# Gathers of a graph kernel: from a loop with carried waits to straight-line code with constant waits

### What does this kernel compute?

```python
x = _layernorm(x + _L0_gnn_ref(x, edge_index, conv_w, ...))          # x1
W = jnp.einsum('rb,bio->rio', w_comp, bases)
msg = x[edge_src] * edge_norm[:, None]                               # rows of x1 gathered by edge
seg = edge_type * N + edge_dst
agg = jax.ops.segment_sum(msg, seg, num_segments=R * N).reshape(R, N, -1)
x = _layernorm(x + jnp.einsum('rni,rio->no', agg, W))
```

### What was edited?

GpSimd's part of the relational layer is written out: every gather of all 17 chunks is an instruction of its own, and the waits on the indices and on TensorE's finished batches are against constants. The addition at the head of each batch and the semaphore `s_pch` that it raised are gone. The wait for the stored x1 stands once, ahead of all. Which batch a gather waits for is as before, and so are the buffers and the indices.

```diff
             with pool.If(covered == 1):
-                def gathers(c, first, count=TPB):
-                    for g in range(sum(1 for a in GB if a < count)):
-                        pool.wait_ge(s_idx, 3 * c + g + 1)
-                        pool.wait_ge(s_x1d, 16 * NUB)
-
-                        for j in range(GB[g], min(count, GB[g + 1])):
-                            q = j // BT
-                            if j % BT == 0:
-                                if not first or q:
-                                    pool.wait_ge(s_pch, c * TB + q)
-                                if not first or q > AHEAD:
-                                    pool.wait_ge(s_mu, c * TB + (q - AHEAD))
-                                nc.gpsimd.tensor_tensor(fst[:, 12:13], epst[:, 0:1], epst[:, 0:1], ALU.add).then_inc(s_pch, 1)
-                            nc.gpsimd.indirect_dma_start(out=gat[:, j, :], out_offset=None, in_=x1_d,
-                                                         in_offset=bass.IndirectOffsetOnAxis(ap=idxg[:, j:j + 1], axis=0)).then_inc(s_g[j // BT], 16)
-                gathers(0, True)
-                with pool.Fori(1, NCHK - 1) as c:
-                    gathers(c, False)
-                gathers(NCHK - 1, False, count=LTILES)
+                pool.wait_ge(s_x1d, 16 * NUB)
+                for c in range(NCHK):
+                    for j in range(TPB if c < NCHK - 1 else LTILES):
+                        if j in GB:
+                            pool.wait_ge(s_idx, 3 * c + GB.index(j) + 1)
+                        if j % BT == 0 and c * TB + j // BT > AHEAD:
+                            pool.wait_ge(s_mu, c * TB + j // BT - AHEAD)
+                        nc.gpsimd.indirect_dma_start(out=gat[:, j, :], out_offset=None, in_=x1_d,
+                                                     in_offset=bass.IndirectOffsetOnAxis(ap=idxg[:, j:j + 1], axis=0)).then_inc(s_g[j // BT], 16)
             with pool.Else():
```

### What did one profiled run look like?

One profiled execution on the slowest core, in us unless ns is written; L12 is line 12 of the kernel. 1 busy time (PEld: TensorE's weight loads), 2 busy tenths in 40 slices (PEclk: granted clock), 3 DMA queues, 4 the chain that ended last, 5 costly groups with the idle time before them and its releaser, 6 DMA issues.

```text
span 1282.8 us, 22522 instructions
## 1 busy us (share of the span) xinstructions
PE 1099.6 (86%) x7214; PEld 883.1 (69%) x7214; DVE 836.4 (65%) x1950; ACT 621.0 (48%) x1554; POOL 621.0 (48%) x803
## 2 busy tenths in 40 slices
PE   2346899999999999947988998889998998899886
PEld 1245555567445644747878887888888888888876
DVE  3669899995366456665565666566666665676553
ACT  2158888885100300055555655555555555655540
POOL 3234000000310000018778777787787777877874
PEclk9566999999999999978999999999999999999998
DMA  5180000001100101032222211221222122222221
GB/s 142 42 251 11 1 2 1 1 2 50 26 9 1 51 1 49 3 97 63 54 54 56 55 52 53 54 54 53 54 54 54 52 54 53 54 53 55 53 55 39
DMA packets 45727, 61.62 MB, mean 48 GB/s; under 512 B 15786, under 2 KB 33687, under 8 KB 45028
## 3 DMA queue, kind: packets, MB, share of 16 engines
q0 software_dynamic: 18768, 38.73, 11.5%
q1 hardware_dynamic: 26900, 22.10, 6.3%
HBM read 49.09 MB, written 6.89 MB: 44 GB/s over the span
## 4 chain that ended last, share of the span: by engine, by line
POOL 32%; PE 32%; issue 17%; DVE 10%; DMA 5%; ACT 2%; POOLq 1%; DVEq 1%; ACTq 0%
POOL arena L749 28%; PE ps L1387 19%; DVE arena L1027 6%; PE ps L1504 4%; POOL arena L748 2%; DMA arena<-x_scratch,arena 2%; PE ps L1518 2%; PE ps L1376 2%; PE ps L1485 2%; PE ps L1524 2%; PE ps L1403 1%; ACT arena L809 1%; DVE arena L1001 1%; DMA dinv_col<-dinv_scratch 1%; ACT arena L807 1%
## 5 line engine op out<-in xcount | busy, mean ns | idle before, releaser
L749 POOL DMA_INDIRECT arena<-x_scratch,arena x548 | 519.7, 948 | 139.4 <-issue 127.2
L1504 PE MATMUL ps<-hT,arena 128*128 128x192 f32 (+8 forms) x1492 | 298.9, 315 | 73.4 <-DMA arena<-x_scratch,arena 70.1
L1387 PE MATMUL ps<-arena,u 125*128 125x480 fp8e5 (+1 forms) x1575 | 360.3, 353 | 0.8 <-ACT arena L809 0.8
L1504 PEld LDWEIGHTS ps<-hT,arena 128*128 128x128 f32 x1492 | 242.4, 199 | 107.3 <-issue 61.3
L1220 DVE SCALAR_TENSOR_TENSOR u<-ps,arena 128x200 f32<-128x200 f32 x512 | 182.3, 419 | 151.2 <-PE ps L1518 151.2
L887 ACT COPY arena<-ps 125x400 f32<-125x400 f32 x256 | 124.2, 486 | 309.6 <-PE ps L1518 309.6
L1518 PE MATMUL ps<-u,dinv_all 128*125 128x200 f32 x1024 | 228.5, 346 | 10.2 <-ACT dinv_all L879 10.2
L1524 PE MATMUL ps<-arena 125*128 125x256 f32 x800 | 232.0, 379 | 0.0
L1387 PEld LDWEIGHTS ps<-arena,u 125*128 125x128 bf16 x1575 | 151.1, 97 | 104.2 <-ACT arena L809 1.0
L1518 PEld LDWEIGHTS ps<-u,dinv_all 128*125 128x125 f32 x1024 | 184.8, 194 | 22.4 <-issue 12.8
L1208 DVE SCALAR_TENSOR_TENSOR hT<-ps,arena 128x192 f32<-128x192 f32 x548 | 190.8, 408 | 10.1 <-DVE arena L1265 3.3
(11 more groups left out here) (169 smaller groups left out, 738.0 us busy)
## 6 DMA issues: line engine op xcount, KB each, us to landing
arena<-x_scratch,arena POOLq DMA_INDIRECT x548, 2.5
arena<-hT SPq DMA_DIRECT2D x3, 1562.5 KB, 7.1
arena<-in_x_dram SPq DMA_DIRECT2D x2, 1562.5 KB
edge_scratch<-arena SPq DMA_DIRECT2D x5, 403.0 KB, 8.4
dinv_all<-dinv_scratch SPq DMA_DIRECT2D x1, 1562.5 KB, 15.9
h_scratch<-hT SPq DMA_DIRECT2D x1, 1562.5 KB, 8.3
x_scratch<-arena SPq DMA_DIRECT2D x6, 250.0 KB
arena<-edge_scratch SPq DMA_DIRECT2D x4, 274.0 KB, 10.9
```

The lines of the kernel that those rows point to most:

```text
L749: nc.gpsimd.indirect_dma_start(out=gat[:, j, :], out_offset=None, in_=x1_d, in_offset=bass.IndirectOffsetOnAxis(ap=idxg[:, j:j + 1], axis= ...
L1387: return T.matmul(ps[:, agg_bank(l, c), 0:CW[c]], u[0:BLK, s, k, :], region[:, s, 0:CW[c]], start=(first and s == 0 and k == 0), stop=(end ...
L1504: last = T.matmul(o, gat[:, j, :], mov[:, q % MS, j % BT, :, a - LO[j]:b - LO[j]], start=False, stop=False, skip_group_check=True)
```

### What were the times without the change?

| | |
|---|---|
| median of 3 runs | 1285.15 us (1284.86 to 1285.36) |
| the profiled execution | 1284.75 us, span 1282.8 us |
| mean granted TensorE clock | 0.943 |
| busy in the span | TensorE 86%, VectorE 65%, ScalarE 48%, GpSimd 48% |
| the chain that ended last, by engine | POOL 32%, PE 32%, issue 17%, DVE 10%, DMA 5% |
| its costliest line | POOL L749 (the gathers), 28% |

### Did it help?

Run time went down by 1.2%.

| | before | after |
|---|---|---|
| median | 1285.26 us (1284.86 to 1285.62) | 1269.95 us (1267.67 to 1270.5) |
| profiled execution | 1284.75 us, span 1282.8 us | 1270.5 us, span 1268.7 us |
| mean granted TensorE clock | 0.943 | 0.942 |

The kernel after takes 0.9875 of the time before (95% interval 0.9863 to 0.9887): 15.3 us less by the medians, and 14.1 us less by the two profiled spans.

The account below looks back on a forecast made before the run. It took GpSimd's issue rate as the bound: 699.8 us of gathers and additions against 687.7 us without additions, 12.1 us gained, about 1 us taken off, so 1285.15 - 11 = 1274 us, between 1270 and 1283 us.

Parts of the forecast that it names:

- GpSimd's issue rate sets the time: Relational layer: GpSimd never rests, issuing 548 gathers of 0.948 us and 183 additions; TensorE held a gather only five times, 1.5 us.
- an addition does not cost its 0.205 us: Head of each batch on GpSimd: the addition sits mostly in a gap that exists anyway; starts 1.32 us apart against 1.25.
- The size of the saving at a boundary: Between batches on GpSimd: about 0.07 us back at each; by the sums 699.8 us against 687.7 us, 12.1 us.
- The 1 us taken off: Batch boundaries: the remaining wait for TensorE may cost a little and TensorE may not follow everywhere; about 1 us less gain.
- The way to the other side: GpSimd halts for fresh straight-line instructions, 1 us for each of 16 chunks: 4 us lost, 1289 us; chance of slower 0.09.

### Why was the prediction right in its mechanism and short in its size?

The main cause of the measured gain: GpSimd's row of 548 gathers sets the time of the relational layer, and each of the 183 additions, with the semaphore wait that goes with it, made that row about 0.08 us longer. Without them the row shrank by 14.8 us, from 698.2 to 683.4 us between the starts of its first and last gather, and the kernel got 15.3 us faster by the medians. Put back alone into the straight-line code, the additions and their semaphore brought the whole time back: 1283.63 us against 1283.93 us of the kernel before, run beside it, a ratio of 0.9996 (0.9986 to 1.0005). With the loop kept, the additions cut from 183 to 50 and GpSimd free to run up to seven batches ahead of TensorE in place of four, the kernel took 1273.07 us, 10.9 us less; with an addition ahead of every one of the 548 gathers it took 1314.3 us.

Point by point:

- **That GpSimd's issue rate sets the time: right.** In each of these kernels the end moved with the number of additions, by 0.082 to 0.084 us for each one by the times. TensorE, which was busy for 86% of the span and looks like the limit on the page, followed both ways: its matmuls waited 70.1 us for gathered rows before, 65.6 us without additions and 91.6 us with 548 of them.
- **That an addition does not cost its 0.205 us, because most of it falls into a gap: right.** Between two gathers there is an idle gap of 0.30 us in any case. With an addition in it the gap becomes about 0.37 us, so that the two start 1.32 us apart in place of 1.25 us: the addition begins about 0.02 us after the gather, takes 0.20 us, and 0.15 us follow.
- **The size of the saving at a boundary: too small, and this is the step that failed.** The forecast compared 699.8 us for the gathers and additions of the kernel before with 548 gathers at 1.255 us each, 687.7 us, and so came to 12.1 us; the row measured 14.8 us less. It gives no row for the 1.255 us, which is the mean of the two spacings inside a batch of the kernel before, 1.26 and 1.25 us. The first of them is lengthened by the addition as well: the gather right behind an addition takes 0.96 us in place of 0.944 us. So an addition's price was counted across its own gap alone, and not in the gather behind it. Undisturbed gathers follow each other at 683.4 / 547 = 1.249 us, as the last pair of a batch, 1.25 us apart, had shown before the change. With 1.249 us the same sum is 699.8 - 548 x 1.249 = 15.3 us. That this is just the difference of the medians is in part chance: the row got 14.8 us shorter and the profiled span 14.1 us.
- **The 1 us taken off because the batch's wait for TensorE stays and TensorE may not follow everywhere: wrong.** A batch boundary with its wait for TensorE now takes the same 1.25 us as any other pair, and no two gathers of the kernel after start more than 1.30 us apart. The rows that seem to show GpSimd waiting for TensorE (2.0 us in 7 cases before, 6.4 us in 21 cases after) come to 0.3 us each, the ordinary gap; the forecast read such gaps, 1.5 us in five cases, as TensorE holding gathers up.
- **The way to the other side, that GpSimd halts while fresh straight-line code is brought in, 1 us for each of 16 chunks: it did not come.** No row had given that 1 us. With the additions in, straight-line code and loop both took 698.2 us from the first gather to the last, so the written-out instructions held GpSimd up nowhere by an amount that shows in the sum, and a widest spacing of 1.30 us leaves no room for a halt of 1 us.

The range ended at 1270 us and the time came to 1269.95 us, with runs from 1267.67 to 1270.5 us. Both mistakes, 2.7 us in the size of the row's saving (12.1 for 14.8 us) and 1 us for the waits, lay on the same side.

The Trainium skill, "Perfetto Trace Analysis", section 'What "DMA-bound" means', names, among others, two cases: the DMA engines themselves are the limit, or the track of the engine that issues the transfers is solid with DMA instructions, which are descriptor generation. This trace is nearer to the second, though GpSimd's track is not solid: in the kernel before, between 570 and 1255 us, GpSimd was busy for 545.3 of 685 us, additions included, and its gaps of 0.15 and 0.30 us stand between, while the DMA engines were busy for 0.21 of the time.

```profile
core 0: us, PE busy (x) PEld busy (x) DVE busy (x) ACT busy (x) POOL busy (x), PEclk, DMA share, GB/s
570.00:1255.00 685.00, 615.17 (x3539) 563.65 (x3538) 427.83 (x1315) 364.00 (x931) 545.27 (x716) 0.97 0.21 56
```

### What carries over to other kernels?

When an engine issues without a pause, price a small instruction on it by the distance between the starts of its neighbours with and without it, not by its own duration: here a 0.205 us addition, with its semaphore, cost 0.08 us. Take the undisturbed distance from a pair that the instruction cannot have touched, and look at the neighbours' durations too, since part of the price can sit in the instruction behind. And before an idle row is read as a wait, divide it by its count: waits that all equal the ordinary gap are none.

### What did the runs show that was not expected?

- A gather right behind an addition took 0.96 us on GpSimd in place of 0.944 us; with an addition ahead of every gather the median of all 548 was 0.958 us. This is between a sixth and a fifth of the addition's price. Why it is so was not tried.
- The turn of GpSimd's hardware loop and its waits against register values cost nothing that could be measured: 1283.93 us with the loop, 1283.63 us without it, with the same additions. Nor does the turn show in the row: by the count of the gathers, the first gather of a chunk started 1.31 to 1.32 us after the last of the chunk before at every turn, as behind any other addition and as in the straight-line code with additions.
